# Graph layers on one core: four layer-2 chunks per iteration, and the diagonal read from the matrix pieces in SBUF

## The chip, the cores and the metric

The kernel runs on one core of a Trainium2 chip (trn2). The metric is the device time of one execution, in microseconds (us); lower is better.

## What is computed

The inputs are a matrix `adj` of 10000x10000 in f32 (400 MB), nearly all zeros: besides the diagonal each row holds about two entries. `x` and the item features are 10000x128.

```python
def _L0_gnn_ref(user_feat, item_feat, adj, W_item, b_item, W_user, b_user):
    h = item_feat @ W_item.T + b_item
    b = user_feat @ W_user.T + b_user
    return jax.nn.relu(adj @ h + b)

def _L1_gnn_ref(H, A_tilde, W):
    d_inv_sqrt = jnp.sum(A_tilde, axis=1) ** (-0.5)
    A_norm = d_inv_sqrt[:, None] * A_tilde * d_inv_sqrt[None, :]
    H_next = A_norm @ H @ W
    return jax.nn.relu(H_next)
x = _layernorm(x + _L0_gnn_ref(x, item_feat, adj, W_item, b_item, W_user, b_user), axis=-1)
x = _layernorm(x + _L1_gnn_ref(x, adj, W), axis=-1)
```

## The kernel before

**The stream.** The matrix is read once, in 79 tiles of 128 rows (the last has 16), each in four pieces of 2500 columns (1.25 MB). SyncE issues the loads (L373) in order into a ring of `ADJ_RING` = 7 slots; a load waits until ScalarE has taken the signs (L773) of the piece that had its slot. TensorE folds the signs with powers of two (L568), and VectorE turns the sums into a list of the nonzero columns of each row, without the row's own (`find`, L942 to L970, and `entries`, L976 to L995). Each tile has a list of three bands of at most 128 entries (`CH` = 3): chunk q = 2 holds the columns of the first third of all tiles, q = 1 those of the second, q = 0 the last.

**The pipeline.** Each engine runs through iterations i = 0 to 88; iteration i works on tile i in its first stage (signs, fold), on i - 1 in `find`, on i - 2 in `entries`, and so on to i - 7, when y, the scaled product that layer 2 gathers, is stored to HBM (L782). GpSimd issues in iteration i the gathers for tile i - 2: three of matrix values (`vraw`, L511) and three of item rows (`G`, L515), after an addition that makes the indices of the values (`vix`, L505), which waits for `rel` of VectorE.

**Layer 2.** For each of the 237 chunks GpSimd gathers rows of y (`gather_y`, L482, into `Gy`, a ring of 8), VectorE builds a matrix `My` (L1044) and TensorE multiplies (L640 in the iterations, L690 behind them). A chunk can be done in the stream once the rows of its band are stored: q = 2 from iteration 33, q = 1 from iteration 59. A planner (L65 to L76) lists at most `EARLY` = 3 chunks for an iteration in the stream, and `LATE` = 4 for those behind it. That gives 3 per iteration from 33 to 44, then 2, one from 46 to 58, 3 from 59 to 78, and 4 from 79; 143 in all. The other 94 follow after the iterations, tile by tile (L519 to L521, L679 to L691), with the last layer norm. They wait until the whole of y is stored.

**The diagonal.** Row i's own entry is kept out of the list. Its value is in `diag` [128, 79], loaded by SyncE with a strided access of 4-byte elements: `load_group` takes eight tiles' diagonals (L381) and eight tiles of x (L383), once before tile 1 and once behind the loads of tiles 2, 10, 18, ... 66. `diag` scales the row's own item features in `add_diagonal` (L1018) and its own y in layer 2 (L1056).

**The order on VectorE** in iteration i: `row_steps` (L933, L934; it waits for TensorE's `offsets`), `norm`, the additions and the `My` of the early chunks, `find`, `entries`, `scatter`, `add_diagonal`, `residual`, `scale_y` (L1038).

Of the kernel before, what the change touches and what calls it, by code (L numbers as in the profile page):

```python
# [5 lines left out]
P = 128  # L6
# [4 lines left out]
ALU = mybir.AluOpType  # L11
# [5 lines left out]
PIECES = 4  # L17
SLOTS = 16
CH = 3
RING = 3  # L20
ADJ_RING = 7
SIGN_RING = 3
EARLY = 3
LATE = 4
GRING = 8
MRING = 4
XT = 8
# [5 lines left out]
def gnn_kernel(nc, x, adj, item, W_item, b_item, W_user, b_user, W1, out):  # L33
# [5 lines left out]
    N, D = x.shape  # L39
    assert D == P  # L40
    NT = -(-N // P)
    TAIL0 = N - P
    NFULL = N // P
    REST = N - NFULL * P
# [6 lines left out]
    PW = N // PIECES  # L51
# [10 lines left out]
    ITERS = NT + STAGES  # L62
# [36 lines left out]
    adj_flat = adj.rearrange("a (b o) -> (a b) o", o=1)  # L99

    with ExitStack() as ctx:
        def sb(name, shape, dt=F32):
            return ctx.enter_context(nc.sbuf_tensor(name, shape, dt))
# [4 lines left out]
        def sem(name):  # L108
            return ctx.enter_context(nc.semaphore(name))
# [76 lines left out]
        G2 = [sb(f"Gy{b}", [P, P]) for b in range(GRING)]  # L186
        M2 = [sb(f"My{b}", [P, P]) for b in range(MRING)]
        diag = sb("diag", [P, NT])
        row_key = sb("row_key", [P, NT])
        agg = [sb(f"agg{b}", [P, D + 3]) for b in range(2)]  # L190
        xT = [sb(f"xT{b}", [P, P]) for b in range(2)]
# [29 lines left out]
        s_wT = sem("weights_transposed")  # L221
        s_wTc = sem("weightsT_copied")
        s_x = [sem(f"x_landed{g}") for g in range(2)]
        s_diag = [sem(f"diagonal_landed{g}") for g in range(2)]
        s_adj = [sem(f"adj_landed{s}") for s in range(ADJ_RING)]
        s_sign = [sem(f"signs_written{p}") for p in range(PIECES)]
        s_fold = [sem(f"signs_folded{p}") for p in range(PIECES)]
# [113 lines left out]
        def height(t):  # L341
            return REST if t == NT - 1 else P

        def live(t):
            return 0 <= t < NT

        def landed(g):

            return 16 * (g // 2 + 1) + (16 if g == XG - 1 else 0)

        def stored(t):
            return 16 * (t // RING + 1)


        batches = [list(range(b, min(b + OB, NFULL))) for b in range(0, NFULL, OB)] + [[NT - 1]]
        NSTORED = 16 * len(batches)
# [8 lines left out]
        def _(sp):  # L365
            def load(t):
                n = height(t)
                for p in range(PIECES):
                    k = PIECES * t + p
                    if k >= ADJ_RING:  # L370
                        j = k - ADJ_RING
                        sp.wait_ge(s_sign[j % PIECES], j // PIECES + 1)
                    sp.dma_start(piece[k % ADJ_RING][0:n, :],  # L373
                                 adj[rows(t), p * PW:(p + 1) * PW]).then_inc(s_adj[k % ADJ_RING], 16)

            diag_view = adj_flat[0:(NFULL * P - 1) * (N + 1) + 1:N + 1, :].rearrange("(t p) o -> p (t o)", p=P)
            tail_view = adj_flat[NFULL * P * (N + 1):(N - 1) * (N + 1) + 1:N + 1, :]

            def load_group(g):
                t0, t1 = g * XT, min((g + 1) * XT, NFULL)  # L380
                sp.dma_start(diag[:, t0:t1], diag_view[:, t0:t1],  # L381
                             allow_slow_non_contiguous=True).then_inc(s_diag[g % 2], 16)
                sp.dma_start(xall[:, t0:t1, :],  # L383
                             x[t0 * P:t1 * P, :].rearrange("(b p) d -> p b d", p=P)).then_inc(s_x[g % 2], 16)
                if g == XG - 1:
                    sp.dma_start(diag[0:REST, NFULL:NT], tail_view,
                                 allow_slow_non_contiguous=True).then_inc(s_diag[g % 2], 16)
                    sp.dma_start(xall[0:REST, NFULL, :], x[NFULL * P:N, :]).then_inc(s_x[g % 2], 16)

            load(0)  # L390
# [55 lines left out]
        def _(pool):  # L446
# [39 lines left out]
            seen = -1  # L486
# [4 lines left out]
                    if last >= 0:  # L491
                        pool.wait_ge(s_yst[b], stored(last))

            for i in range(ITERS):
                for t, q in early[i]:
                    if LAST_TILE[q] > seen:
                        seen = LAST_TILE[q]
                        wait_stored(seen)
                    gather_y(chunk_of[t, q])
                t = i - 2  # L500
                if live(t):
                    r = t % RING
                    pool.wait_ge(s_val, max(t - (RING - 1), 0))
                    pool.wait_ge(s_idx, t + 1)
                    pool.tensor_tensor(vix[r][:, :], rel[r][:, :], tile_base[r][:, :], ALU.add).then_inc(s_vix, 1)  # L505
                    pool.wait_ge(s_vix, 2 * t + 1)
                    pool.wait_ge(s_agg, max(t - (RING - 1), 0))
                    pool.tensor_tensor(tile_base[r][:, :], tile_base[r][:, :], ring_step[:, :],
                                       ALU.add).then_inc(s_vix, 1)
                    for q in range(CH):  # L510
                        pool.indirect_dma_start(vraw[r][:, q:q + 1], None, adj_flat,  # L511
                                                bass.IndirectOffsetOnAxis(ap=vix[r][:, q:q + 1], axis=0)
                                                ).then_inc(s_vg[r], 16)
                    for q in range(CH):
                        pool.indirect_dma_start(G[r][:, q, 0:D], None, item,  # L515
                                                bass.IndirectOffsetOnAxis(ap=jall[:, t * CH + q:t * CH + q + 1], axis=0),
                                                bounds_check=N - 1, oob_is_err=False).then_inc(s_G[r], 16)

            wait_stored(NT - 1)  # L519
            for c in range(NEARLY, NT * CH):  # L520
# [373 lines left out]
        def _(dve):  # L894
# [11 lines left out]
            def link(ins):  # L906
                need(mark(ins))
# [19 lines left out]
            last.then_inc(s_cst2, 1)  # L927
            dve.wait_ge(s_cst2, NCST2)

            def row_steps(t):  # L930
                dve.wait_ge(s_small, t + 1)
                dve.wait_ge(s_fld, t)
                nc.vector.tensor_copy(fields[t % 2][:, 1:NF], psS[:, CH:])  # L933
                nc.vector.tensor_tensor(steps_m[:, :, :], iota_e[:, :].unsqueeze(1).to_broadcast([P, CH, P]),  # L934
                                        psS[:, 0:CH].unsqueeze(2).to_broadcast([P, CH, P]),
                                        ALU.is_ge).then_inc(s_steps, 1)
# [73 lines left out]
            def add_diagonal(t):  # L1010
                r = t % RING
                dve.wait_ge(s_agg, t + 1)
                dve.wait_ge(s_own[r], 16 * (t // RING + 1))
                if t % XT == 0:
                    dve.wait_ge(s_diag[t // XT % 2], landed(t // XT))
                dve.wait_ge(s_aggT, max(t - 1, 0))
                dve.wait_ge(s_std, max(t - 1, 0))
                nc.vector.scalar_tensor_tensor(out=agg[t % 2][:, 0:C], in0=own[r][:, :], scalar=diag[:, t:t + 1],  # L1018
                                               in1=psG, op0=ALU.mult, op1=ALU.add).then_inc(s_aggv, 1)
# [41 lines left out]
            def count_faults():  # L1061

                dve.wait_ge(s_sign[PIECES - 1], NT)
                dve.wait_ge(s_codes, NT)
                mark(nc.vector.tensor_reduce(sgn_sum, sgn_all[:, :, :], AX_X, ALU.add))
                nc.vector.tensor_scalar(listed, diag[:, :], 0.0, None, ALU.is_gt)
# [15 lines left out]
                nc.vector.memset(bad[:, 2:3], 0.0).then_inc(s_fin, 1)  # L1082

            for i in range(ITERS):
                if live(i - 2):
                    row_steps(i - 2)
                if live(i - 6):
# [150 lines left out]
```

## Time and profile before

| | us |
|---|---|
| median of 3 runs (lowest, highest) | 1346.96 (1345.81, 1349.74) |
| the profiled execution | 1347.68 |
| its span in the trace | 1345.9 |

| engine | busy us | share of the span |
|---|---|---|
| TensorE, matmul | 1052.1 | 78% |
| VectorE | 940.6 | 70% |
| ScalarE | 874.3 | 65% |
| GpSimd | 736.8 | 55% |

The engines' shares are means over the stream of the matrix, which lasts about 1130 us, and the part behind it. No engine is busy all the time in either. In the profile PE is TensorE, DVE VectorE, ACT ScalarE, POOL GpSimd and SP SyncE; a `q` behind the name is the engine's queue, where DMAs are issued. L373 is line 373 of the kernel before. The chain of work that ended last gives 31% of the span to DMA, 28% to TensorE, and 12% each to VectorE and to issue.

### The profile page before, as it was taken

Reading aid. Unit: us, or ns where it says so; the run is one execution under the profiler, and the core shown is the slowest. Engines: PE = TensorE matmul, PEld = TensorE weight load, DVE = VectorE, ACT = ScalarE, POOL = GpSimd, SP = SyncE. Lnnn points to the kernel's source line nnn. Section 1 sums busy time; section 2 is a strip of 40 time slices with the busy share of each in tenths; the row PEclk is TensorE's granted clock in tenths of the full one; section 3 lists DMA queues with packets and bytes.
Section 4 is the critical chain, followed back from the end, with each engine's and each line's share of the span. In section 5 each row is a group of like instructions: output and inputs, shape, how many; then the busy total and the mean of one; then the engine's idle time right before and its main releaser. Section 6 shows DMA issues by size and latency. Waiting matters only on the chain.

```text
span 1345.9 us, 20648 instructions
## 1 busy us (share of the span) xinstructions
PE 1052.1 (78%) x4983; PEld 688.5 (51%) x4983; DVE 940.6 (70%) x4978; ACT 874.3 (65%) x1210; POOL 736.8 (55%) x907
## 2 busy tenths in 40 slices
PE   3688788978889978887785888887877777767775
PEld 1345455545555555554553555554554554645553
DVE  2477757656867677786877677687777766666774
ACT  5677677757867777676776777677667766004553
POOL 1335344435443565665564454666657664677775
PEclk9677877777867787887879788689798986666665
DMA  9999999999999999999998999999999992112322
GB/s 376 385 407 409 348 411 406 363 392 407 407 351 409 408 343 405 404 376 344 408 404 325 409 406 371 393 403 403 337 407 400 404 354 49 27 34 60 86 79 55
DMA packets 121583, 442.92 MB, mean 329 GB/s; under 512 B 34722, under 2 KB 75418, under 8 KB 81460
## 3 DMA queue, kind: packets, MB, share of 16 engines
q1 hardware_dynamic: 76180, 410.50, 76.9%
q0 software_dynamic: 22752, 20.79, 5.6%
q10 hardware_dynamic: 22528, 10.25, 2.7%
q8 instruction: 45, 0.74, 0.2%
q14 instruction: 78, 0.64, 0.1%
HBM read 441.66 MB, written 10.24 MB: 336 GB/s over the span
## 4 chain that ended last, share of the span: by engine, by line
DMA 31%; PE 28%; issue 12%; DVE 12%; SPq 9%; ACT 4%; POOL 4%; ACTq 1%; POOLq 0%; DVEq 0%
DMA arena<-in_adj_dram 28%; PE bank L568 13%; SPq L383 5%; ACT signs L773 3%; POOL Gy L482 3%; DMA Gy<-y_scratch,jall 3%; SPq L373 3%; PE bank L596 2%; PE bank L587 2%; PE bank L620 1%; PE bank L640 1%; PE bank L621 1%; PE bank L690 1%; PE bank L614 1%; DVE agg L1018 1%
## 5 line engine op out<-in xcount | busy, mean ns | idle before, releaser
L773 ACT ACTIVATE signs<-arena 128x2500 bf16<-128x2500 f32 (+1 forms) x316 | 721.3, 2283 | 153.8 <-DMA arena<-in_adj_dram 148.7
L568 PE MATMUL bank<-signs,pow 128*128 128x500 bf16 (+1 forms) x1580 | 505.6, 462 | 212.8 <-ACT signs L773 212.1
L568 PEld LDWEIGHTS bank<-signs,pow 128*128 128x128 bf16 (+1 forms) x1580 | 156.6, 112 | 432.3 <-ACT signs L773 254.8
L482 POOL DMA_INDIRECT Gy<-y_scratch,jall x237 | 237.1, 1000 | 73.6 <-issue 66.7
L515 POOL DMA_INDIRECT G<-in_L_gnn_item_feat_dram,jall x237 | 237.6, 1003 | 72.2 <-issue 70.1
L511 POOL DMA_INDIRECT vraw<-in_adj_dram,vix x237 | 227.0, 958 | 74.6 <-issue 71.9
L505 POOL TENSOR_TENSOR vix<-rel,tile_base 128x3 uint32<-128x3 uint32 x79 | 14.8, 188 | 370.6 <-DVE vall L1001 333.0
L1018 DVE SCALAR_TENSOR_TENSOR agg<-own,diag,bank 128x129 f32<-128x129 f32 x79 | 27.5, 348 | 126.6 <-PE bank L596 126.5
L829 ACT ACTIVATE sq<-agg 128x2 f32<-128x2 f32 x79 | 16.0, 202 | 139.2 <-DVE agg L1027 139.2
L933 DVE COPY fields<-bank 128x19 f32<-128x19 f32 x79 | 14.0, 177 | 131.8 <-PE bank L581 131.7
L587 PEld LDWEIGHTS bank<-fields,steps_m 128*128 128x128 f32 x474 | 94.7, 268 | 21.2 <-issue 10.1
L690 PE MATMUL bank<-Gy,My 128*128 128x128 f32 x188 | 62.7, 433 | 32.9 <-DMA Gy<-y_scratch,jall 24.2
L596 PEld LDWEIGHTS bank<-G,M 128*128 128x128 f32 x474 | 80.4, 231 | 15.3 <-issue 5.3
L587 PE MATMUL bank<-fields,steps_m 128*128 128x20 f32 x474 | 83.6, 311 | 2.3 <-DVE steps_m L934 2.3
L1044 DVE TENSOR_SCALAR My<-iota_e,rall,vall 128x128 f32<-128x128 f32 x237 | 74.4, 353 | 12.5 <-PE bank L690 12.2
L596 PE MATMUL bank<-G,M 128*128 128x129 f32 x474 | 79.8, 314 | 0.0
L846 ACT ACTIVATE arena<-bank,scales 128x128 f32<-128x128 f32 x79 | 27.7, 363 | 79.5 <-PE bank L690 79.3
L1006 DVE TENSOR_SCALAR M<-iota_e,rall,vall 128x128 f32<-128x128 f32 x237 | 67.8, 342 | 3.2 <-DVE vall L1001 0.3
L690 PEld LDWEIGHTS bank<-Gy,My 128*128 128x128 f32 x188 | 43.2, 285 | 49.8 <-DVE My L1044 32.8
L792 ACT COPY aggT<-bank 128x128 f32<-128x128 f32 x79 | 20.6, 261 | 69.9 <-PE bank L614 68.4
L942 DVE TENSOR_REDUCE low_all<-bank 128x1 f32<-128x500 f32 x79 | 53.0, 671 | 15.7 <-PE bank L568 15.7
L640 PE MATMUL bank<-Gy,My 128*128 128x128 f32 x286 | 52.5, 318 | 10.1 <-issue 4.6
(150 smaller groups left out, 1946.7 us busy)
## 6 DMA issues: line engine op xcount, KB each, us to landing
arena<-in_adj_dram SPq DMA_DIRECT2D x312, 1250.0 KB, 20.7
own<-in_L_gnn_item_feat_dram ACTq DMA_DIRECT2D x78, 64.0 KB, 8.4
y_scratch<-arena ACTq DMA_DIRECT2D x78, 64.0 KB
out_dram<-arena SPq DMA_DIRECT2D x19, 256.0 KB, 2.4
arena<-in_x_dram SPq DMA_DIRECT2D x9, 512.0 KB, 22.0
vraw<-in_adj_dram,vix POOLq DMA_INDIRECT x237, 5.9
G<-in_L_gnn_item_feat_dram,jall POOLq DMA_INDIRECT x237, 6.1
Gy<-y_scratch,jall POOLq DMA_INDIRECT x237, 3.2
```

The costliest lines, as they stand in the source:

```text
L383: sp.dma_start(xall[:, t0:t1, :], x[t0 * P:t1 * P, :].rearrange("(b p) d -> p b d", p=P)).then_inc(s_x[g % 2], 16)
L482: pool.indirect_dma_start(G2[c % GRING][:, :], None, y_dram[0:known, :], bass.IndirectOffsetOnAxis(ap=jall[:, t * CH + q:t * CH + q + 1], ...
L511: pool.indirect_dma_start(vraw[r][:, q:q + 1], None, adj_flat, bass.IndirectOffsetOnAxis(ap=vix[r][:, q:q + 1], axis=0)).then_inc(s_vg[r], 16)
L515: pool.indirect_dma_start(G[r][:, q, 0:D], None, item, bass.IndirectOffsetOnAxis(ap=jall[:, t * CH + q:t * CH + q + 1], axis=0), bounds_ch ...
L568: last = nc.tensor.matmul(psM[t % 2][:, 0:CW], pow2[0:n, blk, :], src[0:n, j * CW:(j + 1) * CW], start=(blk == 0), stop=(blk == NB - 1))
L587: last = nc.tensor.matmul(psF4[:, q, :], steps_m[:, q, :], fields[t % 2][:, :], start=True, stop=True)
L596: last = nc.tensor.matmul(psG, M[t % 2][:, q, :], G[r][:, q, :], start=(q == 0), stop=(q == CH - 1))
L640: nc.tensor.matmul(psL[n], M2[c % MRING][:, :], G2[c % GRING][:, :], start=True, stop=True).then_inc(s_L2, 1)
L690: nc.tensor.matmul(psL2[t % len(psL2)], M2[c % MRING][:, :], G2[c % GRING][:, :], start=False, stop=(c == last_chunk[t])).then_inc(s_L2, 1)
L773: nc.scalar.activation(signs[k % SIGN_RING][0:n, :], piece[k % ADJ_RING][0:n, :], ACT.Sign, accum_out=sgn_all[0:n, t, p:p + 1]).then_inc(s ...
L1006: last = nc.vector.tensor_scalar(M[t % 2][:, q, :], iota_e[:, :], rall[:, c:c + 1], vall[:, c:c + 1], ALU.is_equal, ALU.mult)
L1044: nc.vector.tensor_scalar(M2[c % MRING][:, :], iota_e[:, :], rall[:, at:at + 1], vall[:, at:at + 1], ALU.is_equal, ALU.mult).then_inc(s_M2, 1)
```

## The change

`EARLY` is 4. The planner then lists 4 chunks per iteration from 33 to 40, two in 41, one from 42 to 58, 4 from 59 to 83, and the rest by 86: 158 in all, and 79 are left for behind the iterations, one per tile. In iterations 78 and later GpSimd issues the gathers for tile i - 2 ahead of the early chunks, not behind them.

The diagonal is no longer loaded. `own_diagonal(t)`, the first work of VectorE in iteration t + 1, multiplies the part of the piece in which the tile's own columns lie with the identity and sums each row into `diag`. Tiles 19, 39 and 58 lie across two pieces and take two such operations and an addition. The own columns are in piece 0 for tiles 0 to 19, then in 1, 2 and 3 in turn. The load into the slot of such a piece waits for this read too.

```diff
-EARLY = 3
+EARLY = 4
@@
+        def own_columns(t):
+            c0, c1 = t * P, t * P + height(t)
+            return [(p, max(c0, p * PW) - c0, min(c1, (p + 1) * PW) - c0)
+                    for p in range(c0 // PW, (c1 - 1) // PW + 1)]
@@ SyncE
                         sp.wait_ge(s_sign[j % PIECES], j // PIECES + 1)
+                        if j % PIECES in [o[0] for o in own_columns(j // PIECES)]:
+                            sp.wait_ge(s_diag, j // PIECES + 1)
@@
-                sp.dma_start(diag[:, t0:t1], diag_view[:, t0:t1],
-                             allow_slow_non_contiguous=True).then_inc(s_diag[g % 2], 16)
@@
-                    sp.dma_start(diag[0:REST, NFULL:NT], tail_view,
-                                 allow_slow_non_contiguous=True).then_inc(s_diag[g % 2], 16)
@@ GpSimd
+            for i in range(ITERS):
+                if i < NT - 1:
+                    gather_early(i)
+                if live(i - 2):
+                    gather_items(i - 2)
+                if i >= NT - 1:
+                    gather_early(i)
@@ VectorE
+            def own_diagonal(t):
+                n = height(t)
+                segments = own_columns(t)
+                for m, (p, a, b) in enumerate(segments):
+                    dve.wait_ge(s_sign[p], t + 1)
+                    lo = t * P + a - p * PW
+                    into = diag[0:n, t:t + 1] if len(segments) == 1 else diag_part[0:n, m:m + 1]
+                    last = nc.vector.scalar_tensor_tensor(
+                        out=junk_d[0:n, a:b], in0=piece[(PIECES * t + p) % ADJ_RING][0:n, lo:lo + b - a], scalar=1.0,
+                        in1=ident[0:n, a:b], op0=ALU.mult, op1=ALU.mult, accum_out=into)
+                if len(segments) == 2:
+                    link(last)
+                    last = nc.vector.tensor_tensor(diag[0:n, t:t + 1], diag_part[0:n, 0:1], diag_part[0:n, 1:2], ALU.add)
+                last.then_inc(s_diag, 1)
@@
-                if t % XT == 0:
-                    dve.wait_ge(s_diag[t // XT % 2], landed(t // XT))
@@
             for i in range(ITERS):
+                if live(i - 1):
+                    own_diagonal(i - 1)
                 if live(i - 2):
                     row_steps(i - 2)
```

GpSimd, the end of its queue before: a batch of early chunk gathers, the item gathers of tile 78 (from `vix` on), and what is left:

```order
L482 DMA Gy<-y_scratch,jall 128x128 x4
L505 TENSOR_TENSOR vix<-rel,tile_base 128x3
L508 TENSOR_TENSOR tile_base<-tile_base,ring_step 128x3
L511 DMA vraw<-in_adj_dram,vix 128x1 x3
L515 DMA G<-in_L_gnn_item_feat_dram,jall 128x128 x3
L482 DMA Gy<-y_scratch,jall 128x128 x118
```

The same place now (further ahead, tile 76's gathers follow on those of tile 75 with no chunk gather between):

```order
L485 DMA Gy<-y_scratch,jall 128x128 x4
L509 TENSOR_TENSOR vix<-rel,tile_base 128x3
L512 TENSOR_TENSOR tile_base<-tile_base,ring_step 128x3
L515 DMA vraw<-in_adj_dram,vix 128x1 x3
L519 DMA G<-in_L_gnn_item_feat_dram,jall 128x128 x3
L485 DMA Gy<-y_scratch,jall 128x128 x102
```

118 chunk gathers stood behind the last item gathers, and 102 do now; four stand ahead of them in both.

SyncE at the second group load, before, with the semaphores that each load waits for:

```order
L373 DMA arena<-in_adj_dram 128x2500 [waits signs_written3]
L373 DMA arena<-in_adj_dram 128x2500 [waits signs_written0]
L381 DMA diag<-in_adj_dram 128x8x1
L383 DMA arena<-in_x_dram 128x8x128
L373 DMA arena<-in_adj_dram 128x2500 [waits signs_written1]
```

And now:

```order
L383 DMA arena<-in_adj_dram 128x2500 [waits signs_written3]
L383 DMA arena<-in_adj_dram 128x2500 [waits diagonal_read,signs_written0]
L388 DMA arena<-in_x_dram 128x8x128
L383 DMA arena<-in_adj_dram 128x2500 [waits signs_written1]
L383 DMA arena<-in_adj_dram 128x2500 [waits signs_written2]
```

The diagonal's load is gone, and one load in four waits for VectorE's read too.

## Rows read from the trace of the kernel before

**Rows 1.** The strip of forty equal slices, share of the DMA engines and their rate.

```profile
DMA  9999999999999999999998999999999992112322
GB/s 376 385 407 409 348 411 406 363 392 407 407 351 409 408 343 405 404 376 344 408 404 325 409 406 371 393 403 403 337 407 400 404 354 49 27 34 60 86 79 55
```

**Rows 2.** SyncE's waits (total, times, longest), and matrix loads with us to landing.

```profile
SPq L373 <- ACT signs L773: 817.6, 254, 7.9
...
arena<-in_adj_dram SPq DMA_DIRECT2D x312, 1250.0 KB, 20.7
```

**Rows 3.** Sign rows (x) in stretches: us, ScalarE busy, clock, DMA share, GB/s.

```profile
64.00:1092.40 1028.40, 680.64 (x576) 0.81 0.99 389
176.10:256.80 80.70, 56.40 (x48) 0.78 1.02 409
...
513.10:584.90 71.80, 47.22 (x40) 0.88 1.02 403
...
747.90:828.70 80.80, 56.40 (x48) 0.82 1.02 407
...
976.40:1092.40 116.00, 75.75 (x64) 0.93 1.02 403
```

**Rows 4.** SyncE's queue at one group load: start us, us, instruction.

```profile
246.16 0.95 SPq L381 DMA_DIRECT2D diag<-in_adj_dram  x1
247.16 14.37 SPq L383 DMA_DIRECT2D arena<-in_x_dram  x1
...
261.58 5.48 SPq L373 DMA_DIRECT2D arena<-in_adj_dram  x2
```

**Rows 5.** Stretches at group loads: PE, PEld, DVE, ACT, POOL, clock, DMA share, GB/s.

```profile
264.00:268.00 4.00, 4.00 (x14) 2.37 (x12) 2.57 (x21) 3.47 (x5) 1.35 (x3) 0.50 0.68 149
...
256.00:292.00 36.00, 27.57 (x121) 17.57 (x119) 20.47 (x113) 21.41 (x28) 16.25 (x20) 0.72 0.93 347
...
714.00:748.00 34.00, 22.62 (x112) 14.58 (x111) 19.06 (x106) 20.38 (x25) 18.71 (x23) 0.80 0.87 325
```

**Rows 6.** The same view near the end of the stream; then ScalarE's queue there.

```profile
1119.00:1126.00 7.00, 4.57 (x13) 2.47 (x13) 1.46 (x9) 4.78 (x7) 4.65 (x7) 0.50 0.12 37
...
1123.60 2.29 ACT L773 ACTIVATE signs<-arena 128x2500 bf16<-128x2500 f32 x1 [2.22 <-DMA arena<-in_adj_dram]
```

**Rows 7.** GpSimd in time: tiles 76, 77, 78, and the first and last chunk gather behind.

```profile
1142.58 0.18 POOL L505 TENSOR_TENSOR vix<-rel,tile_base 128x3 uint32<-128x3 uint32 x1 [9.36 <-DVE vall L1001]
...
1159.30 0.18 POOL L505 TENSOR_TENSOR vix<-rel,tile_base 128x3 uint32<-128x3 uint32 x1 [3.34 <-DVE vall L1001]
...
1167.85 1.00 POOL L482 DMA_INDIRECT Gy<-y_scratch,jall  x1 [0.30 <-issue]
...
1172.76 0.25 POOL L505 TENSOR_TENSOR vix<-rel,tile_base 128x3 uint32<-128x3 uint32 x1
...
1181.13 1.00 POOL L482 DMA_INDIRECT Gy<-y_scratch,jall  x1 [0.30 <-issue]
...
1334.18 1.00 POOL L482 DMA_INDIRECT Gy<-y_scratch,jall  x1 [0.31 <-issue]
```

**Rows 8.** VectorE's groups: busy us, mean ns, idle before and releaser.

```profile
L1018 DVE SCALAR_TENSOR_TENSOR agg<-own,diag,bank 128x129 f32<-128x129 f32 x79 | 27.5, 348 | 126.6 <-PE bank L596 126.5
...
L969 DVE DVE_READ_ACCUMULATOR junk<-picked 128x1 f32 x237 | 19.5, 83 | 0.0
...
L933 DVE COPY fields<-bank 128x19 f32<-128x19 f32 x79 | 14.0, 177 | 131.8 <-PE bank L581 131.7
```

**Rows 9.** Around tile 16's slot and behind the stall: SyncE, VectorE and ScalarE in time.

```profile
228.55 0.33 SPq L373 DMA_DIRECT2D arena<-in_adj_dram  x1
...
232.29 0.33 SPq L373 DMA_DIRECT2D arena<-in_adj_dram  x1
...
243.18 0.34 DVE L1038 TENSOR_SCALAR arena<-bank,scales 128x128 f32<-128x128 f32 x1
...
272.30 2.29 ACT L773 ACTIVATE signs<-arena 128x2500 bf16<-128x2500 f32 x1 [0.17 <-DMA arena<-in_adj_dram]
```

More of the change, by code:

```diff
@@ L188, in gnn_kernel @@
         diag = sb("diag", [P, NT])
+        diag_part = sb("diag_part", [P, 2])
+        junk_d = sb("junk_d", [P, P])
         row_key = sb("row_key", [P, NT])
@@ L223, in gnn_kernel @@
         s_x = [sem(f"x_landed{g}") for g in range(2)]
-        s_diag = [sem(f"diagonal_landed{g}") for g in range(2)]
+        s_diag = sem("diagonal_read")
         s_adj = [sem(f"adj_landed{s}") for s in range(ADJ_RING)]
@@ L372, in load @@
                         sp.wait_ge(s_sign[j % PIECES], j // PIECES + 1)
+                        if j % PIECES in [o[0] for o in own_columns(j // PIECES)]:
+                            sp.wait_ge(s_diag, j // PIECES + 1)
                     sp.dma_start(piece[k % ADJ_RING][0:n, :],
                                  adj[rows(t), p * PW:(p + 1) * PW]).then_inc(s_adj[k % ADJ_RING], 16)
-            diag_view = adj_flat[0:(NFULL * P - 1) * (N + 1) + 1:N + 1, :].rearrange("(t p) o -> p (t o)", p=P)
-            tail_view = adj_flat[NFULL * P * (N + 1):(N - 1) * (N + 1) + 1:N + 1, :]
             def load_group(g):
                 t0, t1 = g * XT, min((g + 1) * XT, NFULL)
-                sp.dma_start(diag[:, t0:t1], diag_view[:, t0:t1],
-                             allow_slow_non_contiguous=True).then_inc(s_diag[g % 2], 16)
                 sp.dma_start(xall[:, t0:t1, :],
@@ L492, in wait_stored, with gather_early @@
                         pool.wait_ge(s_yst[b], stored(last))
-            for i in range(ITERS):
+            def gather_early(i):
+                nonlocal seen
                 for t, q in early[i]:
@@ L499, in _ @@
                     gather_y(chunk_of[t, q])
[L500 to L517, printed above, removed]
@@ new lines, in gather_items @@
+            def gather_items(t):
+                r = t % RING
+                pool.wait_ge(s_val, max(t - (RING - 1), 0))
+                pool.wait_ge(s_idx, t + 1)
+                pool.tensor_tensor(vix[r][:, :], rel[r][:, :], tile_base[r][:, :], ALU.add).then_inc(s_vix, 1)
+                pool.wait_ge(s_vix, 2 * t + 1)
+                pool.wait_ge(s_agg, max(t - (RING - 1), 0))
+                pool.tensor_tensor(tile_base[r][:, :], tile_base[r][:, :], ring_step[:, :],
+                                   ALU.add).then_inc(s_vix, 1)
+                for q in range(CH):
+                    pool.indirect_dma_start(vraw[r][:, q:q + 1], None, adj_flat,
+                                            bass.IndirectOffsetOnAxis(ap=vix[r][:, q:q + 1], axis=0)
+                                            ).then_inc(s_vg[r], 16)
+                for q in range(CH):
+                    pool.indirect_dma_start(G[r][:, q, 0:D], None, item,
+                                            bass.IndirectOffsetOnAxis(ap=jall[:, t * CH + q:t * CH + q + 1], axis=0),
+                                            bounds_check=N - 1, oob_is_err=False).then_inc(s_G[r], 16)
@@ L1063, in count_faults @@
                 dve.wait_ge(s_sign[PIECES - 1], NT)
+                dve.wait_ge(s_diag, NT)
                 dve.wait_ge(s_codes, NT)
```

## The prediction

> **What bounds the kernel now.** I read the strip of forty slices first [rows 1]. It splits the run in two: up to about 1100 us the DMA engines are full at 350 to 410 GB/s, and after it they are nearly idle. So there are two kernels to cost: the stream of the matrix, and the tail.
>
> In the stream SyncE waits for a sign, that is for a free slot, 254 times and 817.6 us long, and a piece lands 20.7 us after it was issued, with some six others ahead of it [rows 2]. The stream is bound by transfers; extra work on VectorE or TensorE costs nothing there as long as it stays under a tile's time.
>
> That time I took from the count of sign instructions in stretches that hold no group load [rows 3]; two rows of it make a piece, eight a tile. Without layer-2 chunks: 80.7 us for 6 tiles, 13.45. With one chunk per iteration: 80.8 for 6, 13.5. With three: 71.8 for 5 and 116.0 for 8, together 14.45. So a chunk costs 0.33 us, though the rate hardly falls (409 to 403 GB/s). What it costs is one engine's lag: at the end of the stream the DMA share falls to 0.12, about two of sixteen engines, while ScalarE still waits 2.22 us for a piece [rows 6]. A piece counts when its slowest sixteenth has landed.
>
> The Trainium skill (DMA: Bandwidth & Descriptors, Latency and other measured facts) says that two of the sixteen engines usually run slower, and guesses that the descriptor rings of GpSimd-issued DMAs share their ports. This speaks against moving gathers into the stream: by bytes alone (a third of a tile's 256 listed rows of 512 B, 0.04 MB at 403 GB/s) a chunk would cost 0.1 us. The trace's 0.33 sides with the page, and no row here names the engine.
>
> The tail is GpSimd's. From 1181.13 to 1334.18 us it issues chunk gathers back to back, 117 intervals of 1.308 us [rows 7]; the kernel ends 11.7 us after the last one starts. Nothing else in the tail counts.
>
> **The diagonal loads go.** In [rows 4] the load of 1024 four-byte elements is issued in 0.95 us, then the x load behind it holds SyncE for 14.37 us, and the next two pieces for 5.48. No piece can be queued, the queue runs dry, and from 264 to 268 us the DMA share is 0.68 at 149 GB/s [rows 5]. I read it as a full queue: the diagonal's 1024 descriptors fit behind six pieces, x's 1024 more do not. With x alone there are as many descriptors as before the x load now, and these fitted. So the stall should vanish. What it costs has two readings.
> By pace: from the first sign of tile 4 to that of tile 76, 72 tiles, 1028.4 us [rows 3]. The steady paces give 29 tiles x 13.45 + 29 x 14.45 + 1 x 14.1 + 13 x 13.5 = 998.8, and x's own eight loads of 0.52 MB at 405 GB/s 10.4 more: 1009.2. Left for eight stalls: 19.2 us, 2.4 each.
> By bytes: 36 us at 347 instead of 408 GB/s are 5.4 us lost, 34 us at 325 instead of 405 are 6.7 [rows 5]; some 6 us each, 48 in all.
> Both can be true, since a stall lets the lagging engine catch up, which without stalls it no longer does. I take the pace, which is what the signs saw, and 4 us more for the two group loads before tile 4: 23.2 us gained. The bytes stay the low bound.
>
> **Four chunks per iteration.** The rule gives chunks per iteration of tile 4 to 75: before 12 x 3, 2, 13 x 1, 17 x 3; now 8 x 4, 2, 17 x 1, 17 x 4. At 13.45 + 4 x 0.33 = 14.78 for four: 29 x 13.45 + 25 x 14.78 + 14.1 + 17 x 13.5 = 1003.2 against 998.8, 4.4 us lost, and 0.7 for the last iterations. GpSimd: from one value-index addition to the next with four gathers between, and no wait, 13.46 us [rows 7]; under 14.78, so it keeps up, with little over.
>
> **The tail.** Behind the last item gathers 118 chunk gathers are left before, 102 now: 16 x 1.308 = 20.9 us gained. Of the new order I expect nothing. The item gathers of tile 78 start at 1172.76, behind those of tile 77 (from 1159.30) and four chunk gathers (from 1167.85) [rows 7]; now they stand behind the same things. The batch that slips behind tile 76's items goes into a wait that is there: GpSimd idles 9.36 us before them and 3.34 before those of tile 77. This costs the gain of one batch, 5.2 us, already in the 102. The first gather that needs the last y row comes 23 gathers, 30 us, after tile 78's items; before it came 24 gathers, 31 us, behind, and did not wait.
>
> **Reading the diagonal on VectorE.** One operation of 128x128 per tile, on three tiles two and an addition. Nearest rows: 348 ns for one of its kind, 83 ns for the reading of an accumulator, 0.43 us [rows 8]. It stands ahead of the copy that waits for TensorE 131.7 us in all, 1.75 a time, so it is covered in the stream; uncovered it would be 79 x 0.43 = 34 us spread on a side path. Bound: 0 to 34, I take 0 in the stream, and 1 us in the drain behind it for this and one more addition and scatter per iteration.
> Its price lies in the slot. The piece that holds the diagonal is free only when VectorE has read it. For tile 16 the load that waits for this slot was issued at 232.29; VectorE ends the iteration at 243.18 + 0.34, so now it is at 244.0, 11.7 us later, and three loads queue behind it on SyncE [rows 9]. The piece before it, issued at 228.55, lands 20.7 us later, at 249.2. So the queue still holds 5.2 us when the load comes. A load into an empty queue: two are issued from 261.58 to 267.06, and the first one's sign starts at 272.30 [rows 4, 9]; less 3.3 us for its own transfer, some 2 us pass before data flows. 5.2 covers 2. That is for the first 20 tiles, where the diagonal lies in piece 0; in piece 1 the slot is a piece's time (3.4 us) less late, in piece 3 hardly late. I take 0, bounds 0 and 3 us a tile for 20 tiles.
>
> **Sum.** Span 1345.9 - 23.2 + 4.4 + 0.7 + 1 - 20.9 = 1307.9. The profiled run took 1347.68, 1.8 more than its span, and lies 0.7 over the median: 1309 us.
>
> **Rivals.**
> The bytes count (0.13): all engines gain what the stalls lost, 48 rather than 19 us. 1309 - 29 = 1280. For it: the strip dips by 50 to 80 GB/s each time. Against: engines that run ahead gain nothing for the signs.
> Fourth chunk dearer, or engines that run ahead find their queue empty in the first 20 tiles (0.12): 25 tiles x 0.33 more are 8 us, 20 tiles x 0.7 are 14; 1317 to 1325.
> The x load blocks by itself (0.11), so that the edit doesn't do what it says: the 23.2 stay lost, 1332. Against it stands the 0.95 us of the diagonal's issue.
> The late slot starves the queue (0.09): if every load behind a diagonal slot restarts the engines as at 264 us, some 2.5 to 3 us per tile in 20 tiles, and part of that in the next 20, 60 to 80 us are lost: 1370, slower. It decides once the slot comes later than the 5.2 us that the queue still holds; half of it would end near no change.
> The forecast itself: 0.55.
>
> **How the numbers follow.** Predicted 1309. The range takes in the dearer chunk and the blocking x load above, and part of the bytes case below: 1285 to 1334. No change, within 0.3% (4 us, about what can be told apart here), is the half-starved case, 0.03; slower the starved one, 0.06; all others are faster, 0.91.
>
> **What would show it.** The issue of the x load should take about 1 us, and the strip show no dips; at 14 us it is the x load that blocks. The pace with four chunks should be 14.8 us; near 14.0 the bytes case holds, over 15.2 the lag grows faster. The DMA share in tiles 5 to 19 should stay at 1.0; a share of 0.8 is the starving slot. In the tail 102 gathers at 1.308 us should run without a gap from about 1164 us. Wrong would be all of it if a gap stood before the last 79 gathers, for then the last y row, not GpSimd, sets the tail.

## The result and the profile after

The changed kernel takes 1327.79 us (median of 4 runs, 1326.23 to 1329.53), the kernel before 1346.41 beside it (4 runs): ratio 0.9863, 95% interval 0.985 to 0.9876. That is 18.6 us gained, half of the 37.4 that were forecast. The direction is right and the time lies inside the range, but the size is off by 18.8 us, nearly all of it in one term.

First the strip of forty slices of the kernel after, to be read against [rows 1]:

```profile
DMA  9999999999999999999999999999999995011232
GB/s 383 405 406 382 387 399 383 386 410 400 408 375 405 409 355 394 374 383 395 401 407 357 389 395 402 362 402 392 355 397 381 388 385 159 21 25 37 81 90 78
```

The dips to 325 to 350 have become shallower (355, 374, 357, 362, 355), but they are still there, and between them the rate is more often below 405 than before. Then the first sign row of tile 4 to that of tile 76 (61.4 to 1096.6 us), as in the first of [rows 3] (columns: length, ScalarE busy, clock, DMA share, GB/s):

```profile
61.40:1096.60 1035.20, 682.20 (x576) 0.80 0.99 389
```

72 tiles took 1028.4 us before and take 1035.2 now; the mean rate was 389 GB/s and is 389. Tile 78's first sign starts at 1131.5 us in place of 1131.1. (The execution in this trace took 1329.53 us, the most of the four and 1.7 over their median.) Two stretches of it answer to what the prediction set up: the eight tiles from 978.0 us on that have four chunks each (columns the same),

```profile
978.00:1096.60 118.60, 76.00 (x64) 0.88 1.00 388
```

and tiles 5 to 18, where the diagonal's slot comes latest (columns: length, PE, PEld, VectorE, ScalarE and GpSimd busy, clock, DMA share, GB/s):

```profile
75.00:271.00 196.00, 168.58 (x774) 106.06 (x772) 139.09 (x779) 144.34 (x181) 90.20 (x115) 0.76 0.99 391
```

Four chunks make 118.6 / 8 = 14.82 us a tile where 14.78 was forecast, and the share of 0.99 at 391 GB/s shows no queue that starves. Still, **nothing was gained in the stream**. The gain is all in the tail. GpSimd in order of time, the last gather of items of tile 78, the first chunk gather behind it, and the last one of all:

```profile
1182.88 1.00 POOL L519 DMA_INDIRECT G<-in_L_gnn_item_feat_dram,jall  x1 [0.30 <-issue]
1184.18 1.00 POOL L485 DMA_INDIRECT Gy<-y_scratch,jall  x1 [0.30 <-issue]
...
1316.03 1.00 POOL L485 DMA_INDIRECT Gy<-y_scratch,jall  x1 [0.30 <-issue]
```

Against [rows 7] the block starts 3.1 us later (1184.2 for 1181.1) and ends 18.2 us earlier (1316.0 for 1334.2), which is the whole difference of the two spans (1345.9 and 1327.7). Between these two rows stand 102 gathers at 1.305 us, as forecast; they start at 1184 and not at 1164.

The page's DMA queues of the kernel after (packets, MB, share of sixteen engines' span):

```profile
q1 hardware_dynamic: 66004, 410.46, 77.7%
q0 software_dynamic: 22752, 20.79, 5.4%
q10 hardware_dynamic: 22528, 10.25, 2.8%
```

SyncE's queue, q1, has 10176 packets fewer than before (76180), the diagonal's, and moves the same MB. Its time is 77.7% of 1327.7 = 1031.6 us; before it was 76.9% of 1345.9 = 1035.0. That is 3.4 us of the engines less, a small sum beside the 23.2 us that were forecast for these loads.

Next SyncE's queue at a group load, beside [rows 4]: where the x load held SyncE for 14.37 us it now passes in half a microsecond. The piece behind it does not; its issue takes 5.90 us, where that of a piece mostly takes 0.33 to 0.45.

```profile
254.85 0.47 SPq L388 DMA_DIRECT2D arena<-in_x_dram  x1
255.37 5.90 SPq L383 DMA_DIRECT2D arena<-in_adj_dram  x1
```

Added up from 64 us on, the issues that took SyncE over 2 us each come to 155 us in the kernel before (16 of them) and to 80 us here (13).

And SyncE's waits, beside [rows 2] (waiting line, for whom, total us, times, longest):

```profile
SPq L382 <- DVE junk_d L951: 622.9, 70, 15.7
SPq L383 <- ACT signs L786: 247.2, 109, 7.0
```

SyncE now waits mostly for VectorE's read of the diagonal, up to 15.7 us at a time, and issues the loads that have queued behind it in one burst. A matrix load lands 18.7 us after its issue (median; 20.7 before), so fewer loads are ahead of it. The read itself on VectorE, with its accumulator (busy us, mean ns, idle before):

```profile
L951 DVE SCALAR_TENSOR_TENSOR junk_d<-arena,ident 128x128 f32<-128x128 f32 (+3 forms) x82 | 22.4, 276 | 1.6 <-ACT signs L786 1.6
L951 DVE DVE_READ_ACCUMULATOR junk_d<-arena,ident 128x1 f32 x82 | 6.8, 83 | 0.0
```

So SyncE is held half as long as before, and the time of the stream is the same. That was the question for the experiments.

### The profile page after: what moved, and what is told of

The parts are those of the page before. It is cut to its first block, busy times and chain, and to the rows that moved or that the text cites. A ratio compares the mean times of both kernels' runs of the same rounds, so it can differ in the third digit from the quotient of the medians.

```text
span 1327.7 us, 20914 instructions
## 1 busy us (share of the span) xinstructions
PE 1056.3 (80%) x4983; PEld 691.7 (52%) x4983; DVE 959.2 (72%) x5160; ACT 877.8 (66%) x1210; POOL 737.0 (56%) x907
## 3 DMA queue, kind: packets, MB, share of 16 engines
q1 hardware_dynamic: 66004, 410.46, 77.7%
## 4 chain that ended last, share of the span: by engine, by line
DMA 39%; PE 30%; DVE 12%; issue 10%; ACT 4%; POOL 2%; SPq 1%; ACTq 0%; POOLq 0%; DVEq 0%
DMA arena<-in_adj_dram 37%; PE bank L581 14%; ACT signs L786 3%; PE bank L609 2%; PE bank L600 2%; DMA Gy<-y_scratch,jall 2%; POOL Gy L485 2%; PE bank L633 2%; PE bank L653 2%; PE bank L634 1%; PE bank L627 1%; PE bank L703 1%; PE bank L635 1%; DVE agg L1045 1%; SPq L391 1%
## 5 line engine op out<-in xcount | busy, mean ns | idle before, releaser
L842 ACT ACTIVATE sq<-agg 128x2 f32<-128x2 f32 x79 | 15.9, 202 | 127.0 <-DVE agg L1054 126.6
L703 PE MATMUL bank<-Gy,My 128*128 128x128 f32 x158 | 54.0, 441 | 20.4 <-DMA Gy<-y_scratch,jall 15.5
L653 PE MATMUL bank<-Gy,My 128*128 128x128 f32 x316 | 56.2, 317 | 14.6 <-issue 9.8
L653 PEld LDWEIGHTS bank<-Gy,My 128*128 128x128 f32 x316 | 51.8, 224 | 25.4 <-issue 13.7
L971 DVE TENSOR_REDUCE low_all<-bank 128x1 f32<-128x500 f32 x79 | 53.0, 671 | 14.9 <-PE bank L581 14.9
## 6 DMA issues: line engine op xcount, KB each, us to landing
arena<-in_adj_dram SPq DMA_DIRECT2D x312, 1250.0 KB, 18.7
```

The source lines that it names most:

```text
L653: nc.tensor.matmul(psL[n], M2[c % MRING][:, :], G2[c % GRING][:, :], start=True, stop=True).then_inc(s_L2, 1)
L703: nc.tensor.matmul(psL2[t % len(psL2)], M2[c % MRING][:, :], G2[c % GRING][:, :], start=False, stop=(c == last_chunk[t])).then_inc(s_L2, 1)
L971: nc.vector.tensor_reduce(low_all[:, t:t + 1], m, AX_X, ALU.min)
```

## The experiments

All times are medians; ratios are to the kernel before, run beside them on the same chip (its medians were 1347.36, 1347.19 and 1346.94 us in the three groups of runs), with the 95% interval.

| kernel | us | ratio |
| --- | --- | --- |
| four chunks alone | 1325.57 | 0.9838 (0.9822 to 0.9855) |
| VectorE's read alone | 1342.47 | 0.9967 (0.9955 to 0.9979) |
| no diagonal at all | 1340.23 | 0.9953 (0.9936 to 0.9969) |
| changed kernel, block copied by ScalarE | 1326.96 | 0.9854 (0.9838 to 0.9871) |
| changed kernel, old order | 1320.93 | 0.9805 (0.9792 to 0.9818) |
| the same, x by tile | 1322.21 | 0.9817 (0.9804 to 0.9831) |
| no diagonal, no x behind group 0 | 1328.13 | 0.9857 (0.9842 to 0.9872) |
| EARLY = 1 | 1416.26 | 1.0515 (1.0499 to 1.0531) |
| diagonal loaded twice | 1353.34 | 1.0054 (1.0039 to 1.0068) |
| no diagonal, four chunks | 1320.12 | 0.9801 (0.9788 to 0.9814) |

**Four chunks alone.** The kernel before with one number changed; diagonal loads and order as they were.

```diff
-EARLY = 3
+EARLY = 4
```

> The kernel before with EARLY = 4 alone; the diagonal is still loaded and the order of the gathers is the old one, so 98 chunk gathers are left for the tail instead of 118, worth 20 x 1.308 = 26.2 us. Theory A (the stalls at the group loads cost nothing, because the slowest DMA engine sets the pace and works on or catches up afterwards; the fourth chunk costs 0.33 us as forecast): 1346.4 - 26.2 + 5 = 1325. Theory B (the late slot took back what the stalls gave): also 1325, the slot is as before here. Theory C (the fourth chunk per iteration costs some 20 us of the stream, not 4.4): 1340.

Measured 1325.57 us, 21.8 less. In the old order 20 gathers fewer are left behind tile 78's entries, 20 x 1.308 = 26.2 us; the stream gives back 4.4 of it (tile 78's first sign at 1135.6 for 1131.1). One number of the change does more than the whole change.

**VectorE's read alone.** The changed kernel with EARLY = 3 and the old order.

```diff
-EARLY = 4
+EARLY = 3
...
-                if i < NT - 1:
-                    gather_early(i)
+                gather_early(i)
                 if live(i - 2):
                     gather_items(i - 2)
-                if i >= NT - 1:
-                    gather_early(i)
```

> The kernel before with the diagonal read by VectorE, EARLY = 3 and the old order of gathers. Theory A: 1343 to 1346, since neither the stalls nor the late slot matter. Theory B: 1340 to 1346 too, a gain of 20 and a loss of about as much; run e4 tells it from A. Theory C: 1322 to 1325, the gain of the stalls stands when the fourth chunk is not there.

Measured 1342.47 us, 4.9 less, where the prediction had 23.2. Here is the term that failed. Either the read costs 18 us, or taking the loads out was never worth that much.

**No diagonal at all.** The kernel before without the loads of the diagonal (ten groups and the last tile's) and without the wait for them.

```diff
-                sp.dma_start(diag[:, t0:t1], diag_view[:, t0:t1],
-                             allow_slow_non_contiguous=True).then_inc(s_diag[g % 2], 16)
```

> The kernel before without the loads of the diagonal and nothing in their place: diag stays at 1.0, so the output is not the reference's. No stall, no late slot, three chunks. Theory A: 1342 to 1346. Theories B and C: 1322 to 1326.

Measured 1340.23 us: 7.1 less, with nothing put in the loads' place. So taking the loads out was worth 7 us, and the read and its slot take 2.2 of them by the medians. SyncE's queue at the same x load, and the next entry in it:

```profile
246.07 0.44 SPq L381 DMA_DIRECT2D arena<-in_x_dram  x1
247.97 13.05 SPq L373 DMA_DIRECT2D arena<-in_adj_dram  x1
```

Alone, the x load is issued in 0.44 us, but the queue is full behind it: the next piece holds SyncE for 13.05 us. Before, the x load held it for 14.37 and the next piece for 5.00. **The hold has moved one entry on and is shorter; it has not gone.** From 64 us on the issues of over 2 us add up to 118 us here, for 155 before. The strip of this kernel:

```profile
GB/s 383 406 407 409 367 411 407 376 389 406 410 361 410 408 354 405 404 347 396 408 405 339 409 404 361 394 404 403 349 406 402 381 330 43 27 36 63 82 74 60
```

The dips stay (367, 376, 361, 354, 347, 339), most of them 10 to 20 GB/s shallower than in [rows 1]. They go with the x load and with the hold behind it. The stretch of [rows 5] that had a DMA share of 0.93 at 347 GB/s reads, in this kernel (columns as there):

```profile
256.00:292.00 36.00, 28.73 (x151) 18.94 (x150) 26.41 (x139) 25.74 (x33) 16.14 (x20) 0.85 0.94 359
```

The engines' share is the same to 0.01, and SyncE is held in both. From the first sign of tile 4 to that of tile 34 this kernel takes 417.2 us (61.6 to 478.8), the kernel before 417.0 (64.3 to 481.3); from tile 4 to tile 76 it is 1027.3 for 1028.2. These are single executions: in two of one kernel, the one of the next experiment, tile 33's first sign came at 465.3 and 468.7 us. Of the 7.6 us by which tile 78's first sign comes earlier, 2.7 lie before tile 4, 0.9 in the 72 tiles with eight group loads, and 4.0 behind tile 76, where no group load is. Why they lie there stays open.

**The slot freed early.** In the changed kernel ScalarE copies the 128 columns of the diagonal out of the piece just ahead of its sign, and VectorE reads the copy; the load waits for the copy.

```diff
+                for q, a, b in own_columns(t):
+                    if q == p:
+                        act.wait_ge(s_diag, max(t - 2, 0))
+                        lo = t * P + a - p * PW
+                        nc.scalar.copy(ownb[t % 3][0:n, a:b], piece[k % ADJ_RING][0:n, lo:lo + b - a]).then_inc(s_blk, 1)
```

> The changed kernel, but ScalarE copies the tile's own 128 columns to a small buffer ahead of the sign (79 copies of 0.25 to 0.35 us, ScalarE is a third idle), VectorE reads that copy, and the slot is free as early as before the change. Theory A: 1327 to 1329, as the changed kernel. Theory B: 1305 to 1312. Theory C: 1327.

Measured 1326.96 us, 0.8 under the changed kernel, with the intervals overlapping. SyncE's waits:

```profile
SPq L386 <- ACT signs L794: 810.9, 272, 15.7
...
SPq L384 <- ACT own_block L790: 78.8, 60, 3.4
```

The 622.9 us of waits for VectorE are gone, and nothing comes of it: a late slot costs nothing here that can be told. With its loads issued early again, SyncE is also held longer than in the changed kernel (117 us in issues of over 2 us, for 80), and nothing comes of that either.

> The changed kernel with ScalarE's copy of the own block again, for one look at its queue waits: SyncE's waits for VectorE's read are gone, the time stays 1327 us.

This was one more execution of the kernel above, with the new order of the gathers: 1326.91 us.

**The old order in the changed kernel.** Only the three lines of the order, as shown above, with EARLY = 4.

> The changed kernel with the old order of the gathers: in every iteration the early gathers first and the listed entries' behind them, also from tile 77 on. If the new order costs one batch (four gathers, 5.2 us, which is what the change came out above the sum of its parts: -21.8 for four chunks alone, about -5 for the diagonal, 18.6 measured together), this lands 5 us below the change, at 1321 to 1324 us, and behind tile 78's entries 98 gathers of y are left in place of 102. Rival: the order is free and two gains simply don't add; then 1327 to 1329, within 0.1% of the change.

Measured 1320.93 us, 6.9 below the change, with intervals that lie apart. It is the best of all kernels here, and 26.3 us under the kernel before. GpSimd behind tile 78's entries, first and last:

```profile
1180.23 1.00 POOL L485 DMA_INDIRECT Gy<-y_scratch,jall  x1 [0.30 <-issue]
...
1307.06 1.00 POOL L485 DMA_INDIRECT Gy<-y_scratch,jall  x1 [0.30 <-issue]
```

98 gathers stand there in place of 102, which is 5.2 us, and the block starts 4 us earlier than in the trace of the changed kernel, whose execution was 1.7 us over its median; 5.2 + 1.7 are the 6.9. The batch that the new order moves behind the last items had been free: it fell into GpSimd's wait ahead of them (9.36 us before tile 76's in [rows 7], 7.81 in the changed kernel).

**x by tile.** To the last kernel: one load of 64 KB behind each tile's four pieces, in place of one of 512 KB for eight tiles.

```diff
-            def load_group(g):
-                t0, t1 = g * XT, min((g + 1) * XT, NFULL)
-                sp.dma_start(xall[:, t0:t1, :],
-                             x[t0 * P:t1 * P, :].rearrange("(b p) d -> p b d", p=P)).then_inc(s_x[g % 2], 16)
...
+            def load_x(t):
+                sp.dma_start(xall[0:height(t), t, :], x[rows(t), :]).then_inc(s_x[t % XT], 16)
```

> As the kernel with the old order, and the rows of x come by one DMA of 64 KB per tile behind its four pieces, in place of one of 512 KB for eight tiles. Theory A (the slowest of the 16 DMA engines sets the pace, what a burst delays is caught up): within 3 us of the old-order kernel, 1319 to 1325; the dips of the strip go but the pace between x loads rises from 13.5 to 13.7 us per tile. Theory B (the burst of 1024 small rows itself stops the stream, 3.3 us each time by the strip's dips, of which about 1.3 us are its bytes at 390 GB/s): 8 x 2 = 16 us less, 1305 to 1309.

Measured 1322.21 us; not below the 1320.93 of the same kernel with groups. The strip:

```profile
GB/s 388 409 405 379 396 408 390 401 371 383 405 407 391 396 399 392 374 387 404 393 401 396 357 401 377 388 392 384 387 386 366 380 381 207 30 23 36 82 88 79
```

No issue of SyncE takes over 2 us in this kernel: here the hold is really gone, with all of x's bytes still moved. Against the same kernel with groups (76 us of holds) nothing is gained. A price of their own for the 78 small loads could hide a small gain. The dips are shallower, not gone (371, 374, 357, 366), and more slices between them lie at 379 to 399. From 64 to 1060 us the rate is 390 GB/s with either; here the kernel with x by tile, and below it the one of the next experiment:

```profile
64.00:1060.00 996.00, 799.86 (x4012) 514.77 (x4011) 747.87 (x4113) 713.22 (x899) 543.27 (x664) 0.82 0.99 390
```

```profile
64.00:1060.00 996.00, 818.34 (x4052) 525.12 (x4051) 737.26 (x4004) 724.41 (x915) 538.64 (x664) 0.81 1.00 392
```

A dip in one slice and a peak in the next belong together, and the mean is what counts.

**No group loads.** The kernel without the diagonal, and also without the x loads behind the first.

```diff
-                if t % XT == 2 and t // XT + 1 < XG:
-                    load_group(t // XT + 1)
```

> The kernel before without the diagonal's loads and without the x loads behind the first (the diagonal is the constant 1.0 and tiles 8 to 78 compute on zeros for x; nothing comes in their place). It measures what both loads together cost the stream. By bytes alone (4.6 MB at 390 GB/s = 12 us) it lands 12 us below the kernel without the diagonal (1340.2), at 1328. Theory A (these rows fall on engines that have room): 1336 to 1340. Theory B (each x load stops the stream for 3.3 us): 9 x 3.3 = 30 us, 1310.

Measured 1328.13 us, 12.1 below the kernel without the diagonal. The 4.6 MB at 390 GB/s are 11.8 us: the x loads cost their bytes, and the 118 us of holds that went with them cost nothing that can be told beside. No issue of SyncE takes over 2 us here. Tile 4 to tile 34, and tile 4 to tile 76 (columns as in [rows 3]):

```profile
60.10:473.50 413.40, 283.38 (x240) 0.77 1.00 400
...
60.10:1077.40 1017.30, 681.63 (x576) 0.82 1.00 391
```

30 tiles in 413.4 us, 13.78 each, where the prediction had 13.45 from six tiles between two group loads. And 72 tiles, with the same chunks as before, in 1017.3 us, where the prediction's paces make 998.8. In this trace the sixteen engines' parts of one piece land 2.0 us apart at tile 5, 4.7 at tile 9, 8.2 at tile 12, 11.8 at tile 16 and 12 to 17 from tile 25 on; in the kernel before they are 2.6 to 4.2 us apart at tiles 5, 9, 12, 16, 25 and 33. The holds are not what keeps them together: with x by tile, where SyncE is not held either, they are 2.3 to 4.3 us apart at tiles 5 to 25.

**One chunk.** The kernel before with EARLY = 1.

```diff
-EARLY = 3
+EARLY = 1
```

> The kernel before with EARLY = 1: 46 gathers of y fall into the stream in place of 111, and 65 more are left for the tail, 65 x 1.308 = 85.0 us. By the price of the prediction (0.33 us of the stream for each, 65 x 0.33 = 21.5) the sum is 1347 + 85 - 21 = 1411 us, and tile 76's first sign comes 21 us earlier, near 1071. If a gather costs the stream only its bytes (64 KB at 390 GB/s, 0.17 us, 11 us for 65) it is 1421 and 1082; if the pace comes from the slowest engine and gathers don't load it, 1432 and 1092.

Measured 1416.26 us. 69.1 more, where 65 gathers in the tail are 85.0: the stream gives 15.9 back, 0.24 us per gather. Tile 76's first sign is 14.9 us earlier (1077.6), 0.23 each. The block of gathers at the end starts 17.3 us earlier (1163.8), 0.27 each, and a gather in it takes 1.315 us. So the price is 0.23 to 0.27, below the prediction's 0.33 and over the bytes. Those are not 64 KB, as was expected here: between 64 and 1060 us 54 gathers fewer moved 2.31 MB less, 43 KB or 0.11 us each.

**The diagonal twice.** The kernel before with each diagonal load issued a second time, into a tile that nobody reads.

```diff
                 sp.dma_start(diag[:, t0:t1], diag_view[:, t0:t1],
                              allow_slow_non_contiguous=True).then_inc(s_diag[g % 2], 16)
+                sp.dma_start(diag_again[:, t0:t1], diag_view[:, t0:t1],
+                             allow_slow_non_contiguous=True).then_inc(s_diag[g % 2], 16)
```

> The kernel before with each load of the diagonal issued twice, the second into a tile that nobody reads: 2048 entries of 4 bytes ahead of the x load in place of 1024. In the trace of before the 8062 such packets between 64 and 1060 us took 9.1 ns each, 73.4 us on one engine or 4.6 us shared by sixteen, 0.57 us for a load. Theory A (the DMA engines have no room left, so a load costs their time and nothing else): 9 x 0.57 = 5 us more, 1351 to 1354. Theory P (the term of the prediction: SyncE held up by the queue loses 2.4 us at each stall, and more the longer it is held): the stall grows from 14.4 to over 20 us and the loss with it, 1365 to 1390. Theory N (these entries fall into time that is free): 1346 to 1348.

Measured 1353.34 us, 6.4 more, as the diagonal's removal gave 7.1. SyncE's queue at the group load:

```profile
252.13 1.24 SPq L382 DMA_DIRECT2D diag<-in_adj_dram  x1
253.41 12.37 SPq L384 DMA_DIRECT2D diag_again<-in_adj_dram  x1
265.82 3.09 SPq L386 DMA_DIRECT2D arena<-in_x_dram  x1
```

Now it is the second diagonal load that is held, 12.37 us, and x for 3.09. From 64 us on the issues of over 2 us add up to 154.9 us, for 155.2 before: twice the entries and no longer hold, for 6.4 us where 5 were expected of the entries' time alone. The run does not split the two cleanly, as the packets' records of the 996 us between 64 and 1060 us sum to 977.9 us of sixteen engines, 9.5 less than before.

**No diagonal, four chunks.** EARLY = 4 in the kernel without the diagonal.

> No diagonal loads (the diagonal is the constant 1.0, nothing in their place) and EARLY = 4 with the old order of the gathers. If the parts add, it is 1340.2 - 21.8 = 1318.4 us. Against the same kernel with VectorE's read (1320.9) it says what that read and the later slot cost: 2.5 us by the sum of the parts. If the two gains don't add, it lands at 1321 or above.

Measured 1320.12 us, 0.8 below the changed kernel in the old order, with intervals that overlap. Beside four chunks VectorE's read and its later slot cost nothing that can be told. The parts fall short of adding by 1.7 us, within the spread of these executions (1319.2 to 1322.1).

## Why the prediction was right and wrong

**What bounds the kernel** held: a stream bound by transfers, then a tail of GpSimd's gathers. The tail is 102 gathers without a gap, and the kernel still ends 11.7 us after the last one starts.

**The diagonal loads: the step that failed.** It failed twice, in the mechanism and in the price.

The mechanism: "With x alone there are as many descriptors as before the x load now, and these fitted. So the stall should vanish." The x load does fit, and passes in 0.47 us. But the prediction did not ask whether the piece behind x would fit as well, and it doesn't: that piece holds SyncE in x's stead, 13.05 us without the diagonal and 5.90 at the same place in the changed kernel. The holds from 64 us on went from 155 to 118 us without the diagonal and to 80 in the changed kernel, whose queue is shorter because SyncE waits for VectorE's read (with the early copy they are back at 117). They did not go to nothing, and the dips of the strip, which were to go, stayed.

The price: "Left for eight stalls: 19.2 us, 2.4 each", and 4 at the start, 23.2 in all. Removing the loads gave 4.9 us with VectorE's read and 7.1 without. This miss of 18.3 us is nearly the whole miss of 18.8. And it is not that the holds stayed and kept the 23.2 us: where they are really gone nothing came of it either (x by tile 1322.21 for 1320.93; no group loads 12.1 us, of which x's bytes are 11.8). The fault is in the paces. They were read from six tiles here and thirteen there between the group loads, and they make 998.8 us of the 72 tiles from tile 4 to tile 76. The kernel with no group load at all takes 1017.3 us for them. These 18.5 us were never the group loads' to give back; with them the "19.2" is 0.7, for eight holds and eight times 1024 entries. The prediction said itself that "a stall lets the lagging engine catch up, which without stalls it no longer does". It used this against the low bound by bytes, but not against the paces, where it belongs as well.

The packets' own records from 64 to 1060 us agree. Their time is summed by kind and divided by the sixteen engines:

```
us of 16 engines         before   no diagonal   changed   no group loads
matrix pieces             885.2         891.0     889.4            911.9
x, 512 B each              15.8          15.8      15.8              0
4-byte entries on SyncE's queue 7.2       2.7       2.6              2.6
all packets               987.4         988.7     988.4            995.0
996 less all packets        8.6           7.3       7.6              1.0
fewer than 16 under way    25.9          23.7      23.9             15.3
```

The diagonal's entries took 4.6 us (8062 packets of 9.1 ns), which is most of the 4.9 to 7.1 us gained. The records overlap at times, more than sixteen under way at once, which is how a share of 1.02 comes about in [rows 3]; so 996 less their sum is not the time without work. The last line is: engine time, divided by sixteen, in which fewer than sixteen packets were under way, a lower bound. Of its 25.9 us the diagonal's removal gave back 2.2, and the removal of every group load 10.6. No row shows 23 us that went with the diagonal.

**Four chunks**: forecast 4.4 us lost in the stream, measured 26.2 - 21.8 = 4.4 for them alone. That the sum is right owes something to luck in its parts: over 65 gathers the price is 0.23 to 0.27 us each and not 0.33. Of that the packets of GpSimd's queue account for 0.12 each (44.7 and 38.2 us of sixteen engines between 64 and 1060 us, in which 54 gathers differ). What the rest is stays open; the prediction laid it to one engine's lag. The Trainium skill (DMA: Bandwidth & Descriptors, Latency and other measured facts) says that two of the sixteen engines are usually slower. The parts of a piece that land 12 to 17 us apart with no group loads agree with engines of unequal pace, but no trace here names an engine, and no run took GpSimd's gathers away altogether.

**The tail**: 16 gathers fewer, 20.9 us, held to the gather (the block is 21.2 us shorter, 131.9 for 153.1). It starts at 1184 us and not at 1164, since nothing was won in the stream. The new order was forecast to cost a batch of 5.2 us, counted in the 102; measured 6.9.

**VectorE's read**: 0.36 us (276 and 83 ns) for the 0.43 taken, and covered. **The late slot**: forecast 0, bounds 0 to 3 us a tile; measured 0.8 us over the whole kernel by the early copy. The working by what the queue still holds (5.2 us against 2) agrees with this; no run put the slot late enough to show where it breaks.

**The rivals.** The starved queue and the engines that run dry fall with the early copy. The dearer fourth chunk falls with the four chunks alone. The bytes case (1280) falls with x by tile, where the holds go and no bytes are won. The blocking x load (1332) comes nearest, in its number and half in its mechanism: with x alone SyncE is still held, so the edit doesn't do what it says. But it is the piece behind x that is held and not x, and the 23.2 us that this rival calls lost were not there. None of the rivals was what happened: that the hold moves on by one entry, and that being held costs the stream next to nothing.

With 4.9 in place of 23.2 the forecast's own sum is 1309 + 18.3 = 1327.3, against 1327.8. Its 1.7 us for the drain and the end of the stream were not measured by themselves.

## What to carry to other kernels

When a full queue holds an engine and one of its loads is taken out, ask which load will be the next to be held, and look at the whole queue in the new trace and not only at the load that used to wait. Before such a hold gets a price, measure the stage without any of it: here one kernel with no group loads gave the pace that the forecast had taken from a few tiles between them, and it was 18.5 us off over 72 tiles. A stretch between two disturbances can be faster than the pace without any. A DMA share is a sum of records that overlap (1.02 in [rows 3]), so what it lacks to 1.00 is no measure of what can be won. And where GpSimd's issue sets the tail, a gather belongs in the wait ahead of it: moving one batch of four behind that wait cost 6.9 us, more than was won at the diagonal.

## What the runs showed of the hardware

- A full queue holds SyncE in the issue of a load. With six pieces ahead, the diagonal's 1024 entries were issued in 0.95 us and x's 1024 behind them in 14.37, the next piece in 5.00. With x alone, x took 0.44 us and the next piece 13.05. With the diagonal twice, the second took 12.37 and x 3.09.
- Such holds cost the stream next to nothing while its engines are full: x by tile has none and takes 1322.21 us, the same kernel with 76 us of holds takes 1320.93.
- A packet of 4 bytes takes 9.1 ns of an engine, one of 512 B of x in a group load 31.8 ns, and one of the matrix (10 KB) 394 ns. The 512 B rows of x thus take 2.0 us of the sixteen engines per load of 0.52 MB, not the 1.3 us of its bytes at 405 GB/s.
- Leaving such packets out returns less than their time: with the 15.8 us of x gone, the matrix packets take 399 ns each in place of 394, and the kernel gains the 12 us of the bytes. So the time that a packet takes of its engine isn't fixed, it grows a little when the others are fuller; what they share stays open.
- The engines' shares of one piece land 2 us apart at tile 5 and up to 17 us apart later with no group loads, and some 3 to 4 us apart over the first 33 tiles of the kernel before. It is not the hold that makes the difference, since with x by tile and no hold they are 2.3 to 4.3 us apart up to tile 25. With the same bytes moved, the time per tile is nearly the same: 417.9 us over tiles 4 to 34 with the holds (old order), 418.7 without (x by tile).
